# Three part products for q, k and values, and one maxima tile in sixteen taken over by ScalarE and GpSimd

## What was changed

In the first stage the weights for q, k and v and the normalised, transposed input are each split into a high and a low part, and each product becomes three products of parts in the type float32r (high x high, high x low, low x high) in place of one in float32. The high part of the input is copied by ScalarE from the transposed bank, the low part is subtracted by VectorE. In attention, of the maxima tiles with number 1 mod 4, the second of the four score banks is copied to SBUF by ScalarE and folded from 512 to 64 columns by GpSimd with subtract, clamp and add; VectorE reduces the four folded tiles of a unit at once. The four steps that fold and negate a unit's maxima move from tile 0 to tile 1 of the next unit. Copying the values of a pair of heads moves to the middle of the unit before.

```diff
 RSQRT_SEED = 0x5F3759DF
+FLOAT_MAX = 3.4028234663852886e38
...
         mu_rest = sb("mu_rest", [P, 2, DT])
+        w_qk_hi, w_v_hi = sb("w_qk_hi", [P, DT, 2 * D]), sb("w_v_hi", [P, DT, D])
+        w_qk_lo, w_v_lo = sb("w_qk_lo", [P, DT, 2 * D]), sb("w_v_lo", [P, DT, D])
+        xn_hi, xn_lo = sb("xn_hi", [P, DT, CH]), sb("xn_lo", [P, DT, CH])
         r_cos = [sb(f"r_cos{j}", [P, CH]) for j in range(4)]
...
         neg_t = [sb(f"neg_t{j}", [P, 32]) for j in range(NOUT)]
+        FOLD = 64
+        mx_copy = [sb(f"mx_copy{i}", [P, 512]) for i in range(4)]
+        mx_half = sb("mx_half", [P, 256])
+        mx_fold = [sb(f"mx_fold{i}", [P, 4, FOLD]) for i in range(2)]
         below_last = words[first] + words[attn]
...
         rest_ready = sem("rest_ready")
+        w1_in, w1_hi, w1_lo = sem("w1_in"), sem("w1_hi"), sem("w1_lo")
+        xnlo_ready = sem("xnlo_ready")
         bias_added, x1_ready = sem("bias_added"), sem("x1_ready")
...
         mx_full, mx_free = sems("mx_full", NMX), sems("mx_free", NMX)
+        mx_folded, folds_read = sem("mx_folded"), sem("folds_read")
         pv_done = sems("pv_done", NP)
...
         AHEAD = 6
+        FIRST_FOLDS = 2
...
             return turn * (PERIOD * 4 * KT // NMX) + n // NMX
+        def is_copied(g_off, tile, c):
+            return tile % 4 == 1 and c == 1 and (g_off > 1 or (g_off == 1 and tile >= AHEAD))
+        def fold_count(turn, g_off, tile):
+            return turn * (PERIOD * 4) + (4 * (g_off - 2) + tile // 4 + 1 + FIRST_FOLDS)
...
-            def load_weight(dst, name):
-                sp.dma_start(dst[:, :, :], a[name].rearrange("(t p) n -> p t n", p=P)).then_inc(consts_in, 16)
+            def load_weight(dst, name, arrived=consts_in):
+                sp.dma_start(dst[:, :, :], a[name].rearrange("(t p) n -> p t n", p=P)).then_inc(arrived, 16)
...
             load(0, 1)
-            load_weight(w_qk, "w_qk")
-            load_weight(w_v, "w_v")
+            load_weight(w_qk, "w_qk", w1_in)
+            load_weight(w_v, "w_v", w1_in)
             sp.dma_start(mu[:, :, :], a["mu"]).then_inc(consts_in, 16)
...
             xn_transposes(Banks(pe, ring1, "head", 0), 0, 0)
-            pe.wait_ge(consts_in, 6 * 16)
+            pe.wait_ge(w1_lo, 2)
...
                 banks, p = Banks(pe, ring1, segment, turn), c % 2
-                pe.wait_ge(xnt_ready, turn * NC + (c + 1 + OPEN))
+                pe.wait_ge(xnlo_ready, turn * (DT * NC) + DT * (c + 1))
+                xs, ws, wv = (xn_hi, xn_lo), (w_qk_hi, w_qk_lo), (w_v_hi, w_v_lo)
                 for j in range(4):
-                    by_channel(banks, ("qk", c, j), w_qk, slice(j * P, (j + 1) * P), xn_t[p], DT, 1)
+                    item = ("qk", c, j)
+                    by_parts(banks.claim(item), lambda i, k: ws[i][:, k, j * P:(j + 1) * P],
+                             lambda m, k: xs[m][:, k, :], DT).then_inc(banks.full(item), 1)
                 for pair in range(2):
-                    by_token(banks, ("v", c, pair), pair, xn_t[p], w_v, DT, 1)
+                    item = ("v", c, pair)
+                    dst = banks.claim(item)
+                    for i in range(2):
+                        t0 = (2 * pair + i) * P
+                        last = by_parts(dst[:, i * D:(i + 1) * D], lambda m, k: xs[m][:, k, t0:t0 + P],
+                                        lambda m, k: wv[m][:, k, :], DT)
+                    last.then_inc(banks.full(item), 1)
                 if there(segment, c + 1):
...
                 for ct in range(DT):
+                    copy(xn_hi[:, ct, :].bitcast(F32R), banks.arrived(("t", c, ct)))
+                for ct in range(DT):
                     item = ("t", c, ct)
...
+            act.wait_ge(w1_in, 2 * 16)
+            copy(w_qk_hi[:, :, :].bitcast(F32R), w_qk[:, :, :]).then_inc(w1_hi, 1)
+            copy(w_v_hi[:, :, :].bitcast(F32R), w_v[:, :, :]).then_inc(w1_hi, 1)
             evacuate_t(Banks(act, ring1, "head", 0), 0, 0)
...
+            def copy_scores(turn, u, tile, c):
+                n = max_number(u, tile, c)
+                if u > 2 or (u == 2 and tile // 4 >= 4 - FIRST_FOLDS):
+                    act.wait_ge(mx_folded, fold_count(turn, u - 1, tile))
+                act.wait_ge(mx_full[n % NMX], max_count(turn, n) + 1)
+                copy(mx_copy[tile // 4][:, :], psum[:, NST + n % NMX, :]).then_inc(mx_free[n % NMX], 1)
             def copy_output(turn, j):
...
                         exponentials(turn, j, kt, c)
+                        u, tile = max_tile(j, kt)
+                        if exists(turn, u) and is_copied(u, tile, c):
+                            copy_scores(turn, u, tile, c)
...
+            def low_x(banks, turn, c):
+                dve.wait_ge(xnt_ready, turn * NC + (c + 1 + OPEN))
+                for ct in range(DT):
+                    v.tensor_tensor(xn_lo[:, ct, :].bitcast(F32R), banks.arrived(("t", c, ct)), xn_hi[:, ct, :],
+                                    ALU.subtract).then_inc(xnlo_ready, 1)
             def mix(banks, turn, c):
...
             norm(0, 1)
-            dve.wait_ge(consts_in, 6 * 16)
+            low_x(Banks(dve, ring1, "head", 0), 0, 0)
+            dve.wait_ge(consts_in, 4 * 16)
             v.tensor_scalar(mu_rest[:, :, :], mu[:, :, :], -1.0, 1.0, ALU.mult, ALU.add).then_inc(rest_ready, 1)
...
                 if there(segment, c + 1):
+                    low_x(banks, turn, c + 1)
                     mix(banks, turn, c + 1)
...
+            def folded_maxima(turn, g_off):
+                i0 = 4 - FIRST_FOLDS if g_off == 1 else 0
+                dve.wait_ge(mx_folded, fold_count(turn, g_off, KT - 1))
+                row = KT // 2 * max_head(1)
+                chunk = max_chunk(1, 1)
+                v.tensor_reduce(max_part[g_off % 3][:, row + 2 * i0:row + KT // 2:2, chunk], mx_fold[g_off % 2][:, i0:4, :],
+                                AX.X, ALU.max).then_inc(folds_read, 1)
             def shift_rows(turn, g_off, stage):
...
                         dve.wait_ge(mx_free[n % NMX], max_count(turn, n) + (1 + OPEN))
+                    if g_off > 0:
+                        dve.wait_ge(folds_read, turn * PERIOD + g_off)
                     last = v.tensor_reduce(neg_max[:, :], max_part[g_off % 3][:, :, :], AX.X, ALU.max, negate=True)
...
                 for c in range(4):
-                    maxima(turn, g_off, tile, c)
-                    if tile == 0 and g_off > 0:
+                    if not is_copied(g_off, tile, c):
+                        maxima(turn, g_off, tile, c)
+                    if tile == 0 and c == 3 and g_off > 1:
+                        folded_maxima(turn, g_off - 1)
+                    if tile == 1 and g_off > 0:
                         shift_rows(turn, g_off - 1, c)
...
                         if exists(turn, g_off - 1):
+                            folded_maxima(turn, g_off - 1)
                             for stage in range(4):
...
+            for n, (lo, whole, hi) in enumerate(((w_qk_lo, w_qk, w_qk_hi), (w_v_lo, w_v, w_v_hi))):
+                pool.wait_ge(w1_hi, n + 1)
+                g_.tensor_tensor(lo[:, :, :].bitcast(F32R), whole[:, :, :], hi[:, :, :], ALU.subtract).then_inc(w1_lo, 1)
             pool.wait_ge(tables_in, 3 * 16)
...
+            def fold(dst, src, width):
+                g_.tensor_tensor(mx_half[:, 0:width], src[:, 0:width], src[:, width:2 * width], ALU.subtract)
+                pool.drain()
+                g_.tensor_scalar(mx_half[:, 0:width], mx_half[:, 0:width], FLOAT_MAX, 0.0, ALU.min, ALU.max)
+                pool.drain()
+                last = g_.tensor_tensor(dst, mx_half[:, 0:width], src[:, width:2 * width], ALU.add)
+                pool.drain()
+                return last
+            def fold_scores(turn, u, tile, c):
+                n, src = max_number(u, tile, c), mx_copy[tile // 4]
+                pool.wait_ge(mx_free[n % NMX], max_count(turn, n) + (1 + OPEN))
+                fold(src[:, 0:256], src, 256)
+                fold(src[:, 0:128], src, 128)
+                if u > 2:
+                    pool.wait_ge(folds_read, turn * PERIOD + (u - 2))
+                fold(mx_fold[u % 2][:, tile // 4, :], src, FOLD).then_inc(mx_folded, 1)
+            def copy_values(turn, j):
+                if j > 0:
+                    pool.wait_ge(po_free[j % 3], turn * (PERIOD // 3) + (j // 3 + OPEN))
+                g_.tensor_copy(v_head[buffer(j)][:, :, :, 0:HD],
+                               v_all[:, bass.ds(turn * PERIOD + j, 2), :, :]).then_inc(v_ready, 1)
             def unit(turn, j):
-                if j % 2 == 0:
-                    pool.wait_ge(po_free[j % 3], turn * (PERIOD // 3) + (j // 3 + OPEN))
-                    g_.tensor_copy(v_head[buffer(j)][:, :, :, 0:HD],
-                                   v_all[:, bass.ds(turn * PERIOD + j, 2), :, :]).then_inc(v_ready, 1)
-
+                for kt in range(KT):
+                    u, tile = max_tile(j, kt)
```

(5 more changed lines are left out.)

## The program it belongs to

```python
xn = _layernorm(x)
qkv = einsum('bsd,ed->bse', xn, w_qkv)          # 256 -> 3 x 256
q, k, v = split(qkv); 16 heads of 16 each
q, k = rope(q), rope(k)
attn = softmax(q @ k.T / sqrt(16))               # 64 heads x batch, 2048 x 2048 each
out = (attn @ v) @ w_out.T + b_out
x = x + out + ffn0(xn)                           # ffn0: token shift, sigmoid gate, relu squared
xn = _layernorm(x)
x = x + block1_attn(xn) + block1_ffn(xn)         # a gated scan over tokens, and a small dense stack
```

## The kernel as it stood

| | |
|---|---|
| median time | 3543.96 us (3534.79 to 3544.07, 3 runs) |
| profiled execution | 3542.66 us, span 3540.9 us |
| granted TensorE clock, mean | 0.978 |

### Its profile

The page is one execution under the profiler, slowest core; times in us unless marked ns, Lnnn a source line. Parts: engine busy times, 40 slices in busy tenths (PEclk is TensorE's granted clock), DMA queues, the critical chain, the costliest instruction groups (busy, mean ns, idle before and its releaser), DMA issues.

```text
span 3540.9 us, 82179 instructions
## 1 busy us (share of the span) xinstructions
PE 3427.8 (97%) x29136; PEld 1793.6 (51%) x29136; DVE 3189.1 (90%) x6291; ACT 2665.6 (75%) x4938; POOL 616.9 (17%) x367
## 2 busy tenths in 40 slices
PE   7999799999999999999999999999999998999995
PEld 5666444444444444444444444444444446878785
DVE  6776699999999999999999999999999974878785
ACT  3444188888888888888888888888888885565553
POOL 5888300000000000000000000000000002455544
PEclk9999699999999999999999999999999999999998
DMA  4454412111111211111121111111211120112110
GB/s 148 145 148 138 112 16 31 24 24 25 24 24 31 35 24 24 24 25 23 24 41 25 24 24 24 24 24 28 37 25 24 24 64 28 59 50 72 51 59 24
DMA packets 92136, 159.10 MB, mean 45 GB/s; under 512 B 18624, under 2 KB 54944, under 8 KB 85344
## 3 DMA queue, kind: packets, MB, share of 16 engines
q1 hardware_dynamic: 91744, 153.86, 19.8%
HBM read 93.01 MB, written 60.82 MB: 43 GB/s over the span
## 4 chain that ended last, share of the span: by engine, by line
PE 73%; issue 8%; POOL 5%; DVE 5%; POOLq 3%; ACT 2%; DVEq 2%; DMA 1%; SPq 0%; ACTq 0%
PE psum L720 31%; PE psum L698 21%; PE psum L707 19%; POOLq L1387 3%; POOL r_cos L1388 2%; PE psum L635 1%; POOL r_sin L1386 1%; POOL x_in L1396 1%; POOL parts L1392 1%; DVE psum L1291 1%; DVE stats L1232 1%; ACT xn L959 1%; ACT z L959 1%; DVEq L1230 1%; DVE qk L1322 1%
## 5 line engine op out<-in xcount | busy, mean ns | idle before, releaser
L1169 DVE TENSOR_REDUCE max_part<-psum 128x1 f32<-128x512 f32 x4096 | 2469.7, 679 | 30.2 <-PE psum L698 29.9
L938 ACT ACTIVATE probs<-psum 128x512 f32<-128x512 f32 x4096 | 2153.9, 597 | 332.2 <-PE psum L707 328.6
L698 PE MATMUL psum<-k_stk,q_stk 48*128 48x512 f32 x4096 | 1495.9, 457 | 30.4 <-DMA k_stk<-scratch_k 18.1
L707 PE MATMUL psum<-q_stk,k_stk 50*128 50x512 f32 x4096 | 1461.2, 451 | 2.3 <-ACT probs L938 2.3
L720 PE MATMUL psum<-probs,v_head 128*32 128x340 f32 (+3 forms) x16384 | 1210.9, 390 | 0.1
L698 PEld LDWEIGHTS psum<-k_stk,q_stk 48*128 48x128 f32 x4096 | 660.5, 188 | 564.0 <-issue 413.0
L707 PEld LDWEIGHTS psum<-q_stk,k_stk 50*128 50x128 f32 x4096 | 652.3, 185 | 436.9 <-ACT probs L938 390.0
L720 PEld LDWEIGHTS psum<-probs,v_head 128*32 128x32 f32 x16384 | 377.0, 109 | 463.9 <-issue 442.0
L1424 POOL COPY v_head<-v_all 128x512 f32 (+1 forms) x32 | 19.6, 613 | 2343.4 <-ACT o_head L853 2343.4
L853 ACT ACTIVATE parts<-r_cos 128x512 fp32r<-128x512 f32 x64 | 38.5, 623 | 158.0 <-POOL r_cos L1388 158.0
L1020 ACT ACTIVATE q<-psum,col 128x512 f32<-128x512 f32 x64 | 44.1, 689 | 135.1 <-PE psum L635 135.1
(11 more groups left out here) (154 smaller groups left out, 3268.5 us busy)
## 6 DMA issues: line engine op xcount, KB each, us to landing
q_stk<-scratch_q SPq DMA_DIRECT2D x192, 128.0 KB, 4.5
k_stk<-scratch_k SPq DMA_DIRECT2D x192, 128.0 KB, 7.5
scratch_q<-parts SPq DMA_DIRECT2D x32, 512.0 KB, 3.6
scratch_k<-parts SPq DMA_DIRECT2D x32, 512.0 KB, 4.2
scratch_o<-o_head SPq DMA_DIRECT2D x256, 34.0 KB
x_in<-in_x SPq DMA_DIRECT2D x16, 512.0 KB, 3.9
scratch_x<-x_in SPq DMA_DIRECT2D x16, 512.0 KB, 4.5
a_raw<-scratch_o SPq DMA_DIRECT2D x32, 256.0 KB
```

Of the source, the lines that this page charges most:

```text
L698: mm(psum[:, NST + n % NMX, :], q_stk[buffer(u)][rows, q0:q0 + P].bitcast(F32R), k_stk[buffer(u)][rows, k0:k0 + 512].bitcast(F32R), start= ...
L707: mm(psum[:, n % NST, :], k_stk[buffer(j)][rows, kt * P:(kt + 1) * P].bitcast(F32R), q_stk[buffer(j)][rows, q0:q0 + 512].bitcast(F32R), st ...
L938: nc.scalar.activation(probs[kt % NP][:, c * 512:(c + 1) * 512], psum[:, n % NST, :], ACT.Exp, scale=HD ** -0.5).then_inc(st_free[n % NST], 1)
L1169: v.tensor_reduce(max_part[g_off % 3][:, row, chunk:chunk + 1], psum[:, NST + n % NMX, :], AX.X, ALU.max)\
```

## A guess before measuring

The prediction took VectorE to bound attention and a loop of GpSimd, ScalarE and VectorE to bound the first stage. Its terms summed as 3544 - 93 + 7 = 3458 us; it predicted 3460 us, between 3420 and 3525 us.

## On the chip

Change in run time: -0.8%.

The changed kernel takes 3511.96 us (3510.18 to 3517.47, 4 runs) against 3543.66 us for the kernel before (now with a fourth run): a ratio of 0.992, 95% interval 0.9907 to 0.9932. It is faster by 31.7 us. The profiled execution took 3513.2 us, its span is 3511.4 us, the mean granted clock 0.977.

What follows compares the result with a forecast made beforehand.

Steps and rivals of the forecast that it cites:

- VectorE sets the pace of attention: Attention: VectorE, busy 493.70 us of the 500 us window, bounds the time; its 4096 maxima fill 2469.7 us.
- The unit's 39.1 us: Attention: VectorE's time before the change for 16 key tiles, 68 instructions, taken as 500 x 68 / 870.
- TensorE waits 230.1 us in 1500 for ScalarE's banks, so it has room: Attention: TensorE's 230.1 us of waiting in 1500 us was counted as room, so TensorE would not limit the gain.
- 37.6 us a unit, a part of 2.1 us lost between two nearly full engines: Attention: VectorE needs 37.0 us a unit after the change, but waits between it and ScalarE make it 37.6.
- the 1.5 us a unit, 93 us in all: Attention: expected saving per unit, from 39.1 to 37.6 us, over some 62 units.
- ScalarE's waiting stays when the copies come in, 3680 us: Attention, counter-case: ScalarE keeps 4.9 us of waiting and paces at 41.2 us a unit; slower by over 0.3% got 0.07.
- GpSimd has the time: Attention: GpSimd's nine short passes per copied tile take some 4 us out of each 9.4 us, so they fit.
- The first stage loses about 7 us: First stage: 5 us lost over sixteen chunks, plus a microsecond or two for splitting the weights at the start.
- VectorE's two subtractions fit into its wait: First stage: the subtractions, about 1.4 us, fit into VectorE's waiting of 1.7 us per chunk.
- 0.3 us worse a chunk: First stage: net loss per chunk; copies add 1.25 us, shorter products remove at most 10.0 us of waiting in seven chunks.
- TensorE, called off the loop: First stage: GpSimd, ScalarE and VectorE form a loop of about 21.5 us per chunk; TensorE is full but outside it.

## Review

### Why the gain came out at a good third of the forecast

**The measured outcome and its main cause.** The kernel became 32 us faster (3543.66 to 3511.96 us, ratio 0.992) where about 84 us were forecast; the time lies in the range given, near its upper end. Attention gave 22.8 us and what lies ahead of it 8.9 us; what follows got 2.1 us longer. Attention gave no more because taking maxima from VectorE runs into a loop of TensorE and ScalarE that VectorE isn't part of. With three PSUM banks for the transposed scores, TensorE's sixth score of each two key tiles waits for the third exponential, and ScalarE's next exponentials wait for what TensorE issues behind that score. A round of two key tiles takes 4.78 us, 38.2 us for a unit of eight rounds. Away from the turns of the program's loop a unit took 38.6 us before and 38.2 us after, so the change went down to this bound and no further. The numbers that show it: with the maxima of the changed kernel taken over half of their columns, a unit still took 38.2 us; with one more score bank besides, attention fell from 2464 to 2366 us, a unit to 36.9 us, and the kernel from 3498.6 to 3400.3 us. How much of the 0.4 us a unit comes from the copied tiles and how much from moving the fold steps wasn't separated. With the first stage changed alone attention was 5.6 us shorter than before, so that much of the 22.8 us owes nothing to them.

**"VectorE sets the pace of attention."** True for 0.4 us a unit and no more. It was busy 98.7% of the window, but a second bound lay that close. In the kernel before the rounds already take about 4.8 us through most of a unit, and are longer (4.9 and 5.0 us) mainly around the four small steps of folding and negating. Cutting VectorE's maxima to half of their columns took a unit from 38.6 to 38.2 us in the kernel before, and left it at 38.2 us in the changed one. The unit's 39.1 us was also too long, worked out from counts of records in a window; the exponentials give 38.6 us, and 2485.15 / 64 = 38.8 us with the turns of the loop.

**"TensorE waits 230.1 us in 1500 for ScalarE's banks, so it has room."** This is the step that failed. The wait was taken for slack behind VectorE, and it holds an edge of the loop that sets the pace. It recurs in nearly every round, right behind the exponential that frees the bank, and it didn't shrink when VectorE was relieved (261.3 us after the change; 266.9 us in the kernel before with maxima over half of their columns). The total hides two kinds of gap. About 0.55 us of idle weight loads a round lie behind a burst of products with v; they stay with four score banks, where they show no wait for ScalarE (178.8 us in 322 gaps), and so were no such wait. The other, 0.30 us ahead of the sixth score of a round, is the edge of the loop. The Trainium skill, Perfetto Trace Analysis, section Optimization Strategy, says that the same gap repeating over a stretch, on the engine that should be saturated, can mean that there isn't enough SBUF or PSUM for the next tile. The trace agrees: the 0.30 us came back in nearly every round on TensorE, which is busy 497 us of 500, and the fourth bank removed them.

**"37.6 us a unit, a part of 2.1 us lost between two nearly full engines."** The term that failed is the 1.5 us a unit, 93 us in all: it measured 0.4 us a unit, and attention as a whole gave 22.8 us. VectorE's load was sized about rightly: it is busy 480.89 us of 500, 36.8 us of a unit, where 37.0 were forecast. The busy time of all maxima fell by 119.2 us, not by 250 x 0.603 = 151 us, since each of those left takes 0.611 us of it; the fold's reduction lasts 0.41 us where 0.35 were estimated. What the saving could be worth was not sized rightly, as the loop allows 38.2 us. That the time lies inside the range is luck: with the first stage losing 7 us, as forecast, where it gained 9, it would have been about 3528 us.

**"ScalarE's waiting stays when the copies come in, 3680 us" (the counter-case).** Its idea is half right. ScalarE's waiting is built into the order, but a copy that lies in it is free: the wait fell from 188.1 to 116.1 us in 1500, and with half maxima a unit takes 38.2 us with the copies and without. Each of the 250 copies stands behind the sixth exponential of a round, ahead of 0.25 us and 0.35 us of idle time. The round stays at 4.79 us. With the copied tile moved by one, so that the copy stands behind the second exponential, in the loop, the round took 5.28 us and the kernel 3630.3 us, with the same load on every engine.

**"GpSimd has the time."** Right: it is busy 209 us of 500 in attention, a fold runs 5.2 us from its first pass to its last (1501.69 to 1506.86; the nine passes themselves add up to the 4 us of the forecast) out of some 9.6 us, and no wait of ScalarE or VectorE for it shows among the waits.

**"The first stage loses about 7 us."** Wrong in sign. With the first stage changed alone the kernel took 3534.2 against 3543.4 us. That VectorE's two subtractions fit into its wait was read rightly (12.1 us of waiting in seven chunks became 0.7). The balance on ScalarE was mis-sized. The forecast of 0.3 us worse a chunk doesn't follow from its own terms: 1.25 us of copies against at most 10.0 / 7 = 1.4 us of waiting taken away can come out 0.2 us better. The two copies take 7.8 / 7 = 1.1 us, since they overlap, and the shorter products took away 10.0 - 0.7 = 9.3 us of waiting, 1.3 us a chunk. With that the wait of GpSimd for ScalarE's copies fell over the stage from 49.2 to 40.6 us, 8.6 us, about what the part gained. So TensorE, called off the loop, stood close to it. This is read from the waits; no run took the stage apart. Of the 8.9 us by which the first exponential came earlier, 6.7 us stand at the end of the stage (ScalarE's first instruction behind it at 400.62 against 407.31 us). The other 2.2 us lie in the row of maxima before attention; their cause wasn't separated.

### What to carry to other kernels

Before pricing the relief of an engine that is 98% busy, look for a second loop with nearly the same period: take the start of the same instruction two rounds apart on every other engine, and follow what releases each one. A wait that comes back in every round at the same place, between two engines that hand over few banks, can be a bound and not room; one more bank, tried with the first engine relieved, tells which. Extra work on an engine costs nothing or its whole length depending on where in the round it stands: here the same copy was free behind the sixth exponential and cost 0.5 us behind the second.

### What was unexpected

Banks, and not busy engines, held the time. Moving one bank from the maxima to the scores made the changed kernel 112 us slower (3624.3 us), because the maxima then formed a loop of 5.0 us a round of their own. With that loop relieved by maxima over half the columns, the same move made it 98 us faster.

A product in three parts on float32r took 0.68 us for 512 columns (three matmuls 0.227 us apart, 25.43 to 26.11 us of the changed kernel's timeline), against 0.86 us for the float32 product (two records 0.43 us apart, eight of them from 198.6 to 202.1 us of the kernel before). The granted clock is 1.00 in both stretches. TensorE became free to wait in the first stage: from 140 to 280 us it now waits 18.4 us for VectorE's last addition, and waited 2.4 us before.
